# Last stage of a graph and tropical FFN layer: the product with Wd over seven units instead of six, and another order of gelu, gate, chain and ending

## What was changed

The product with Wd is spread over units 1 to 7 (10 matmuls a unit instead of 11). A unit's gelu and its product with Wc are done in the unit itself instead of one unit ahead, the gate and its product one unit ahead instead of two. ScalarE takes the first Relu of the next unit's chain ahead of the gate and of the last line (`begin`). On VectorE `x_chain` comes ahead of `end_sub`. For the last unit of all the two accumulating DMAs are replaced by two additions on VectorE, with a semaphore of their own. The output additions of a tile (`TAKE`) move from units 2, 3, 5, 6 to units 2, 4, 5, 7 of the next one.

```diff
@@ -1164,7 +1164,7 @@
-    ORDER = ("x_pair", "c_pair", "c_pair2", "c_merge2", "x_6", "c_4", "end_sub", "x_chain", "c_5", "end_mul",
+    ORDER = ("x_pair", "c_pair", "c_pair2", "c_merge2", "x_6", "c_4", "x_chain", "end_sub", "c_5", "end_mul",
              "x_7", "c_6", "c_7")
     DV = len(ORDER)
     ENDS = 2
@@ -1176,7 +1176,7 @@
     AR = 6
-    DOWN_SLOTS = FT - 2
+    DOWN_SLOTS = FT - 1
     DOWN = -(-TT * FT // DOWN_SLOTS)
     TAKE = {-(-(q + 1) * OT * FT // DOWN): q for q in range(OQ)}
     assert (NP, FT % GR, FT % TR, X0 + 3) == (8, 0, 0, NP)
@@ -1216,7 +1216,7 @@
         added = [[sem(f"f_added{par}{k}") for k in range(2)] for par in range(2)]
         summed = [sem(f"f_summed{k}") for k in range(2)]
         ADDS = FT // 2 * 16
-        bias_in = sem("f_bias_in")
+        bias_in, last_done = sem("f_bias_in"), sem("f_last")
         x1v = s.x1_d.rearrange("(n p) d -> p n d", p=P)
         ov = io["out"].rearrange("b n d -> (b n) d").rearrange("(n p) d -> p n d", p=P)
         xTv = s.xT_d.rearrange("(c p) t -> p c t", p=P)
@@ -1224,7 +1224,7 @@
-        AHEAD = 3
+        AHEAD = 1
         def is0(i):
             return isinstance(i, int) and i == 0
@@ -1305,8 +1305,6 @@
                 def add_last(i, f):
                     if f < FT - 1:
                         pool.wait_ge(alu_done, done(i, f + 1, "end_mul"))
-                    elif is_last(i):
-                        pool.wait_ge(alu_done, NI * FT * DV + ENDS)
                     else:
                         pool.wait_ge(alu_done, done(i + 1, 0, "end_mul"))
                     pool.dma_start(cl[:, i % 2, f], gate[:, f % GR], accum_op=ALU.add).then_inc(added[i % 2][f % 2], 16)
@@ -1320,11 +1318,12 @@
                     for f in range(FT):
                         if i > 0 or f > 0:
                             add_last(i - (f == 0), (f - 1) % FT)
+                        if i == NI - 1 and f == FT - 1:
+                            break
                         pool.wait_ge(alu_done, done(i, f, "c_7"))
                         pool.dma_start(cvx[:, f % 2], ccv[:, f % 2], accum_op=ALU.add).then_inc(summed[f % 2], 16)
                         if f == 1 and i > 0:
                             add_bias(i - 1)
-                add_last(NI - 1, FT - 1)
                 add_bias(NI - 1)
             @block.tensor
@@ -1333,7 +1332,7 @@
                 def product(n, w, f, par, slot, banks=range(NB), fresh=False):
-                    if not fresh and banks[0] == 0:
+                    if not fresh and banks[0] == 0 and not (isinstance(n, int) and n < 2):
                         pe.wait_ge(h_read, n - 1)
                     for b in banks:
                         for c in range(DH):
@@ -1344,7 +1343,7 @@
                 def product_ahead(i, f, par, k, banks=range(NB)):
-                    ahead = f + 1 + k
+                    ahead = f + k
                     if is_last(i) and ahead >= FT:
                         return
                     product(i * (2 * FT) + (AHEAD + 2 * f + k), wc if k == 0 else wg, ahead % FT,
@@ -1379,23 +1378,15 @@
                 def step(i, h, par):
                     for f in range(FT):
-                        if f == FT - 2 and not is_last(i):
+                        if f == FT - 1 and not is_last(i):
                             pe.wait_ge(ld_xT[1 - par], (h + par) * 16 + 16)
+                        link(i, f, 0)
                         if is0(i) and f == 0:
-
-                            link(i, f, 0)
                             pe.wait_ge(ld_wc, 16)
-                            product(1, wc, 0, 0, 1, fresh=True)
-                            link(i, f, 1)
-                            product(2, wg, 1, 0, 0)
-                            link(i, f, 2)
-                            product_ahead(i, f, par, 0)
-                        else:
-                            link(i, f, 0)
-                            product_ahead(i, f, par, 0, range(NB // 2))
-                            link(i, f, 1)
-                            product_ahead(i, f, par, 0, range(NB // 2, NB))
-                            link(i, f, 2)
+                        product_ahead(i, f, par, 0, range(NB // 2))
+                        link(i, f, 1)
+                        product_ahead(i, f, par, 0, range(NB // 2, NB))
+                        link(i, f, 2)
                         product_ahead(i, f, par, 1)
                         if not is0(i) and 1 <= f <= DOWN_SLOTS:
                             down(i - 1, 1 - par, f - 1, h + par)
@@ -1430,7 +1421,7 @@
                 last_down(range(FT - 2))
                 pe.wait_ge(added[1][0], tiles * ADDS + 4 * 16)
                 last_down(range(FT - 2, FT - 1))
-                pe.wait_ge(added[1][1], tiles * ADDS + 4 * 16)
+                pe.wait_ge(last_done, 4)
                 last_down(range(FT - 1, FT))
             @block.scalar
@@ -1444,21 +1435,31 @@
                 def product_ahead(i, f, h, par, k):
-                    ahead = f + 1 + k
+                    ahead = f + k
                     if is_last(i) and ahead >= FT:
                         return
                     act.wait_ge(h_ready, i * (2 * FT) + (AHEAD + 2 * f + k + 1))
                     if k == 0:
-                        if ahead == FT and not is0(i):
-                            act.wait_ge(o_ready, i * OQ)
-                        gelu_of(ahead % FT, par if ahead < FT else 1 - par, 1)
+                        if f == 0 and not early(i):
+                            act.wait_ge(o_ready, (i - 1) * OQ)
+                        gelu_of(f, par, 1)
                     else:
-                        if f >= 2:
-                            act.wait_ge(added[par][f % 2], h * ADDS + f // 2 * 16)
+                        if f >= 3:
+                            act.wait_ge(added[par][(f - 3) % 2], h * ADDS + (f - 3) // 2 * 16 + 16)
                         elif not is0(i):
-                            act.wait_ge(added[1 - par][f % 2], (h + par) * ADDS)
+                            act.wait_ge(added[1 - par][(f - 3) % 2], (h - 1 + par) * ADDS + (f - 3 + FT) // 2 * 16 + 16)
                         gate_of(ahead % FT, 0)
+
+                def begin(i, f):
+
+                    act.wait_ge(ld_t[f % TR], i * (FT // TR * 16) + (f // TR * 16 + 16))
+                    if is0(i) and f == 0:
+                        act.wait_ge(chain_fresh, 1)
+                    else:
+                        act.wait_ge(alu_done, done_before(i, f, "x_chain"))
+                    act.activation(chain[:], t[:, f % TR], ACT.Relu, bias=dif[:, 1, f, 0:1],
+                                   scale=dif[:, 0, f, 0:1]).then_inc(relued, 1)
                 def step(i, h, par):
                     for f in range(FT):
@@ -1490,42 +1491,30 @@
                             act.activation(chain[:], chain[:], ACT.Relu, bias=dif[:, 1, f, m:m + 1])\
                                 .then_inc(relued, 1)
-                        act.wait_ge(ld_t[f % TR], i * (FT // TR * 16) + (f // TR * 16 + 16))
-                        if is0(i) and f == 0:
-                            act.wait_ge(chain_fresh, 1)
-                        else:
-                            act.wait_ge(alu_done, done_before(i, f, "x_chain"))
-                        act.activation(chain[:], ti, ACT.Relu, bias=dif[:, 1, f, 0:1], scale=dif[:, 0, f, 0:1])\
-                            .then_inc(relued, 1)
                         first = is0(i) and f == 0
                         relu(0, 0, X0 - 1)
                         relu(1, 1, C0 - 1)
                         if first:
-                            read_first(0)
+                            act.wait_ge(h_ready, 1)
+                            gate_of(0, 0)
                         link(1)
-                        if first:
-                            read_first(1)
                         relu(2, 1, C1 - 1)
                         line(3, 0, 6)
                         link(2)
-                        if first:
-                            read_first(2)
                         line(4, 1, 4)
                         product_ahead(i, f, h, par, 0)
                         line(5, 1, 5)
                         line(6, 0, 7)
                         line(7, 1, 6)
+                        if f < FT - 1:
+                            begin(i, f + 1)
+                        elif not is_last(i):
+                            begin(i + 1, 0)
                         product_ahead(i, f, h, par, 1)
                         line(8, 1, 7)
-                def read_first(n):
-                    act.wait_ge(h_ready, n + 1)
-                    if n == 1:
-                        gelu_of(0, 0, 1)
-                    else:
-                        gate_of(n // 2, 0)
-
                 act.wait_ge(tables_done, 3)
+                begin(0, 0)
                 steps(act, NI, step)
             @block.vector
@@ -1546,8 +1535,7 @@
                         dve.wait_ge(h_read, gelu_read(i, f))
```

(19 more changed lines are left out.)

## The program it belongs to

```python
# x = x + gnn(layernorm(x), adj), then x = x + ffn(layernorm(x)); FFN = 1024, D = 256, 8 pieces
t    = max_d(x[:, None, :] + Wt[None, :, :]) + bt           # computed by the stage before
cvx  = max_p(t * sl_cvx + of_cvx)
ccv  = min_p(t * sl_ccv + of_ccv)
trop = s * cvx + (1 - s) * ccv                              # s = sigmoid(alpha)
classical = gelu(xf @ Wc + bc)
g    = sigmoid(xf @ Wg + bg)
out  = (g * trop + (1 - g) * classical) @ Wd + bd
```

## Baseline

| | before |
|---|---|
| time, median of 3 | 14371.77 us (14366.61 to 14371.87) |
| profiled execution, its own time | 14386.19 us |
| its span | 14384.4 us |
| VectorE busy | 13741.4 us (96%) |
| ScalarE busy | 13390.2 us (93%) |
| GpSimd busy | 10839.8 us (75%) |
| TensorE busy | 10516.9 us (73%) |

### Its profile

How to read it: one execution, slowest core, us unless ns; L and a number is a source line. 1 busy time by engine, 2 the same in 40 slices (tenths; PEclk the granted TensorE clock), 3 DMA queues, 4 the chain that set the end, 5 groups by cost and what they waited for, 6 DMA issues and landing times. The chain is left out here.

```text
span 14384.4 us, 230866 instructions
## 1 busy us (share of the span) xinstructions
PE 10516.9 (73%) x53084; PEld 3940.3 (27%) x53084; DVE 13741.4 (96%) x12671; ACT 13390.2 (93%) x14990; POOL 10839.8 (75%) x3924
## 2 busy tenths in 40 slices
PE   8995666666666666666666666666666666999999
PEld 5663111111111111111111111111111112444545
DVE  7885999999999999999999999999999998999998
ACT  4445999999999999999999999999999999999998
POOL 2333999999999999999999999999999910111111
PEclk9996999999999999999999999999999999999999
DMA  2117888888888888888888888888888876555555
GB/s 66 48 45 244 277 277 277 278 276 278 278 276 278 276 279 276 279 281 279 279 279 278 279 276 279 275 279 278 277 278 278 278 245 210 115 126 124 121 126 119
DMA packets 1110789, 3368.02 MB, mean 234 GB/s; under 512 B 124116, under 2 KB 366556, under 8 KB 1107682
## 3 DMA queue, kind: packets, MB, share of 16 engines
q1 hardware_dynamic: 983304, 2767.49, 59.9%
q0 software_dynamic: 124288, 588.20, 13.7%
q10 hardware_dynamic: 2400, 2.07, 0.1%
HBM read 3052.78 MB, written 153.57 MB: 223 GB/s over the span
## 5 line engine op out<-in xcount | busy, mean ns | idle before, releaser
L1105 ACT ACTIVATE t_achain<-t_achain 128x972 f32<-128x972 f32 x12240 | 10697.9, 1246 | 63.1 <-PE t_achain L1049 62.5
L1129 DVE SCALAR_TENSOR_TENSOR t_vchain<-t_row,cut,t_vchain 128x990 f32<-128x990 f32 x9144 | 10645.2, 1248 | 70.3 <-DMA t_row<-dx_scratch 64.6
L1049 PE MATMUL t_achain<-ax,awt 64*128 64x512 bf16 (+1 forms) x24576 | 4767.6, 377 | 3436.6 <-ACT t_achain L1105 3116.4
L1004 POOL TENSOR_TENSOR t_grun<-t_grun,t_grow 128x3284 f32<-128x3284 f32 x1020 | 6687.8, 6557 | 7.0
L1049 PE MATMUL t_vchain<-vx,vwt 64*128 64x512 bf16 (+1 forms) x18432 | 3626.2, 374 | 103.2 <-DVE t_vchain L1129 60.9
L1049 PEld LDWEIGHTS t_achain<-ax,awt 64*128 64x128 bf16 x24576 | 1177.6, 92 | 7730.2 <-ACT t_achain L1105 7666.5
L1009 POOL TENSOR_SCALAR t_grun<-t_grun,wt 128x1642 f32<-128x1642 f32 x2040 | 3292.0, 1620 | 0.2
L1312 POOL DMA_DIRECT2D f_cl<-f_gate x128 | 110.2, 861 | 1578.5 <-DVE f_gate L1552 1551.7
L1049 PEld LDWEIGHTS t_vchain<-vx,vwt 64*128 64x128 bf16 x18432 | 907.0, 93 | 1054.8 <-DVE t_vchain L1129 1003.4
L1485 ACT ACTIVATE f_piece<-f_t,coef 128x1024 f32<-128x1024 f32 x768 | 919.5, 1231 | 0.0
L1359 PE MATMUL f_chain<-f_t,f_diag 128*128 128x512 f32 x1536 | 780.7, 633 | 141.9 <-ACT f_chain L1498 135.0
(11 more groups left out here) (131 smaller groups left out, 6728.9 us busy)
## 6 DMA issues: line engine op xcount, KB each, us to landing
t_row<-dx_scratch SPq DMA_DIRECT2D x4608, 495.0 KB, 6.2
t_grow<-dx_scratch POOLq DMA_DIRECT2D x256, 1642.0 KB, 11.0
f_t<-t_scratch SPq DMA_DIRECT2D x128, 512.0 KB, 4.1
f_cvx<-f_ccv POOLq DMA_DIRECT2D x128, 512.0 KB, 6.4
f_cl<-f_gate POOLq DMA_DIRECT2D x128, 512.0 KB, 4.4
t_scratch<-t_vout SPq DMA_DIRECT2D x74, 495.0 KB, 5.2
vx<-dxs_scratch SPq DMA_DIRECT2D x576, 48.0 KB
vx<-dxs_scratch SPq DMA_DIRECT2D x576, 44.8 KB
```

The lines of the kernel that those rows point to most:

```text
L1004: pool.tensor_tensor(grun[:, f:f + 2], old, src, ALU.add).then_inc(g_moved, 1)
L1049: mm = pe.matmul(chain[:, lo:hi], weights[p0:p0 + HALF], x[p0:p0 + HALF, 0:hi - lo], start=first, stop=True, skip_group_check=True)
L1105: act.activation(achain[g][:, 0:AW], achain[g][:, 0:AW], ACT.Relu).then_inc(a_relued, 1)
L1129: ins = dve.scalar_tensor_tensor(chain, row[:, r], cut, chain, ALU.max, ALU.max)
```

## On the chip

The edit saved 0.65% of the run time.

The changed kernel takes 14273.85 us (median of four, 14273.09 to 14280.73), against 14370.56 us for the kernel before in the runs taken beside it: a ratio of 0.9935, 95% interval 0.9922 to 0.9948, or 97 us less. In the two profiled executions the last stage itself, counted from VectorE's second table operation to the end of the span, went from 2224.6 to 2132.4 us, 92.3 us less. The two executions differ by 105.5 us (each is slower than its kernel's median), and the other 13.2 us lie in earlier stages, which are the same program in both.

The account below looks back on a forecast made before the run. Three engines nearly balanced in the last stage, TensorE setting the pace in units with the Wd product: tiles fall from 135.0 to 130 us, about 80 us over 16 tiles, some 4 in the first unit, little at the end; 14,290 us, range 14,260 to 14,332.

Parts of the forecast that it names:

- one product less ahead: First unit of the last stage: it reads one product less, some 4 us saved.
- TensorE sets the pace in a unit with the product: Last stage, units with the Wd product: 20 matmuls instead of 22, about 0.44 us less, 16.3 us in six units.
- the wait and the slow restart of TensorE in units without the product: Two units a tile: 3.43 us wait and first link at 3.62 instead of 1.88 us, mostly hidden by early chain step.
- VectorE's 15.8 us: Units without the Wd product: they fall to VectorE's own busy time, 126.63 / 8 us.
- Over 16 tiles, the first without the product: about 80 us: Whole last stage: 5 us less a tile, about 80 us over 16 tiles.
- A tile of 130 us: One tile of eight units in the last stage: 6 x 16.3 + 2 x 16.0 = 130 us, 5 less.
- The two units without the full product: Two of a tile's eight units in the last stage, counted at 16.0 us each.
- Ending VectorE's half gate later: VectorE's order in a unit: gives the accumulating DMA one operation more; no size given.
- 6 us saved by VectorE's additions: End of the program: the last tile's adds on VectorE save some 6 us.
- 5 lost by the later store: End: final output addition of the tile before moves to the eighth unit, delaying store, load and bias; 5 us lost.
- the store, the load and the bias: End of the kernel before: store at 14345.11 and load at 14351.91, then bias, set the last additions at 14379.11.
- The strongest way to be slower: VectorE's chain operation, 1.2 us earlier, waits for the third link in 128 units: about 14,440 us; chance of slower 0.04.

## Review

### Why the prediction was right, and which of its steps were off

The forecast was 14,290 us, in a range of 14,260 to 14,332; measured were 14273.85 us. That is 97 us less than before, where the forecast came to 82. In the last stage, 92.3 us less by the profiles, the main cause is two things at different places. ScalarE takes the first Relu of the next chain ahead of the gate and the last line: with that alone undone the stage is 42.6 us longer, and with that alone put into the old kernel it is 40.6 us shorter. And the product with Wd, spread over seven units, shortens each unit in which TensorE sets the pace: with that alone undone the stage is 31.9 us longer. The remaining 17.8 us belong to the rest of the change. Two kernels with the product in six units and the early chain step, one with the old orders of gelu, gate and ending and one with the new, differ by 19.8 us in the stage: 6.9 in the first unit, which does one product less ahead (the forecast had some 4), and 12.0 in the turns of the tile. The new place of the gelu carries most of that: VectorE's new order alone changed nothing, and the new ending is worth 1.5 to 2.8 us. What the time gained beyond the stage's 92.3 us lies in other stages or in the spread between executions.

1. *TensorE sets the pace in a unit with the product, and two matmul records less make it 16.3 us.* Right to the hundredth: the interval is 16.33 us in every steady unit with ten matmuls a unit and 16.77 with eleven, in all eight kernels that were profiled, whatever else was changed.

2. *With the chain's first step early, the wait and the slow restart of TensorE in units without the product are mostly hidden.* Right for the restart, and not quite for the wait. Before, from the third unit of the first tile on, TensorE waited 3.52 us in each unit, its granted clock was 0.81 to 0.90 over such a unit, and the link behind the wait took 2.78 to 3.75 us. After, it waits twice, 1.10 and 1.84 us, 2.94 in all; but its clock stays at 1.00 (2.4 GHz throughout) and the links take 1.95 us. One unit each, before and then after (after the length come the busy us of TensorE, its weight loads, VectorE, ScalarE and GpSimd, then TensorE's clock):

```profile
12238.00:12255.50 17.50, 15.33 (x28) 6.36 (x28) 14.39 (x13) 14.29 (x14) 0.99 (x2) 0.81 0.42 90
```

```profile
12230.00:12245.40 15.40, 12.47 (x30) 5.12 (x29) 15.33 (x14) 15.40 (x15) 1.71 (x2) 1.00 0.47 102
```

ScalarE is busy 15.40 of 15.40 us and VectorE 15.33, where the forecast had such a unit fall to VectorE's 15.8 us. It is ScalarE that leaves no gap, and the unit takes 15.43 us. The Trainium skill, page "TensorE: Matmul & The Clock Gate", Part 1, says that half rate is the default and activity lifts it; the trace agrees, with the same link at 1.88 us where TensorE came to it busy and at 2.78 to 3.75 us after the wait of 3.52 us.

3. *Over 16 tiles, the first without the product: about 80 us.* This is the step that failed. About 5 us a tile was counted, and no more than that, if anything, for the first, which has no product with Wd to spread. But what the early chain step removes is the wait in units without the product, and the first tile consists of nothing else: its units fell from about 17.5 to 15.43 us, 17.4 us in all, more than any other tile. The other fifteen gave 69.6 us together, 4.8 each in tiles 1 to 14 and 2.3 in the last, a little less than was counted. With the early chain step alone undone the first tile took 143.2 us again, as before.

4. *A tile of 130 us.* Measured 130.8. The two units without the full product were put at 16.0 us each, from VectorE's busy time; the back edge of the loop was left out. There VectorE stands 2.2 us at each of five passages ("issue": nothing that the profile shows ended the wait), 11.0 us in total or 0.8 us a tile. The kernel before has 2.8 us at each, so little of the gain comes from there. The Trainium skill, page "Runtime: NRT & Kernel Launch", section "Instruction fetch mechanics", has a taken branch to a page that is not held wait for its fetch. That would fit an idle time that no semaphore explains; the records of this case don't show the fetch.

5. *Ending VectorE's half gate later gives the accumulating DMA one operation more.* True of the order, and worth nothing: with the old order in the changed kernel the time was 14274.36 us. In tiles 1 to 14 VectorE waited 21.6 us for that DMA before, and 3.2 us with the old order in the new kernel. The change moves something else too. Before, the load of the next output rows was issued 0.1 to 0.5 us after an accumulating DMA; with seven slots it goes out about 8 us after one and 8 to 10 us ahead of the next. With seven slots alone in the old kernel, and VectorE's old order kept, these waits are gone, though the eighth unit is also 4 us longer there. With six slots and the early chain step they are 28.9 us with the old orders and 2.2 us with the new ones. So the seven slots alone, or the new orders alone, seem to be enough. Which of the new orders does it, and whether the load is the reason, was not tried.

6. *At the end, 6 us saved by VectorE's additions and 5 lost by the later store.* The net was right to 1.3 us (0.3 us longer) by luck, as both terms were too large and one was laid to the wrong cause. From VectorE's last joining operation to the end it took:

| us | last unit ended by DMA | by VectorE |
|---|---|---|
| product with Wd in six units | 25.1 (kernel before), 25.0 | 23.5 |
| in seven units | 27.9, 28.2 | 25.4 (changed kernel), 25.4, 25.2 |

So VectorE's additions save 1.5 to 2.8 us and the later store costs 1.9 to 3 us. The forecast had the store, the load and the bias set the end in the kernel before as well. There the load went out at 14351.91 us but the bias only at 14369.22, 0.5 us behind the last accumulating DMA: what held it was the ending by DMA. The store sets the end only with seven units.

7. *The strongest way to be slower: VectorE's chain operation now waits for the third link in every unit.* It did not happen: VectorE waited for TensorE there 1.2 us in all in tiles 1 to 14, and ScalarE's early step waited for VectorE 1.7 us.

The new order of gelu and gate was not named in the forecast as a condition, and it is one. Seven slots alone, in the old kernel, made it 61 us slower: the gelu taken one unit ahead waited 89.0 us, 14 times, for the old tile's product, which then ran on into the same unit. With the gelu in its own unit that wait is absent, and the same seven slots are worth 31.9 us of the stage.

### What to carry to other kernels

Where three engines are within a few per cent of each other, ask for each kind of unit which one sets the pace. Here, work moved from a unit in which the engine was short to one in which it idled paid its full duration (16.77 to 16.33 us a unit), and moving the head of a dependent chain forward in its engine's queue, to where its input was already there, took some 2 us off each unit of the first tile. A pipelined stage has tiles that lack a piece of the work, here the first; count them apart, since a gain in the units without that piece is largest in them (17.4 us against 4.8). The last tile still had it and gained 2.3 us. Before work is spread later into a tile, look at who reuses its input buffer. And where several things lie ahead of the last instruction, check which of them went out last before one is named as the limit.

### What the runs showed that was not expected

Much the same idle time of TensorE cost the clock or did not. In the first tile of the changed kernel, from the third unit on, TensorE waits 1.10 and 1.84 us in every unit and its granted clock stays at 1.00; before, with one wait of 3.52 us in each, it was 0.81 to 0.90. At the turns of the changed kernel waits of 1.07 and then 2.31 us were followed by a link of 3.68 us in two tiles, of 2.66 us in one and of 1.98 us in four.

The last store of 1 MB released its load after 4.3 us in the three profiles with no accumulating DMA near it, and after 6.7 to 7.0 us in the five with one of 512 KB issued 0.3 us ahead of it.

The passage of the hardware loop's back edge cost VectorE 2.2 us a time in the changed kernel and 4.4 us with six slots; the runs don't say why.
